# Sigmoid autoencoder on one core: the output leaves in transfers of two and three chunks in place of three and two

## The chip, the core and the metric
The kernel runs on one core of a Trainium2 chip. What counts is the device time in microseconds of one execution, the median of several runs. All data are 32-bit floats, inputs and outputs lie in the chip's memory (HBM).

## What is computed
```python
h = sigmoid(x @ w + b)          # x: 1024 x 10202, w: 10202 x 32, b: 32
y_pred = sigmoid(h @ w.T)       # y: 1024 x 10202
```
x is 41.8 MB and y is as large; w is 1.3 MB. x is read once, y is written once.

## The kernel before
**Tiles and chunks.** The 1024 rows are eight tiles (0 to 7) of 128 rows. The 10202 columns of a tile are five chunks (0 to 4) of 2048 columns (`CHUNK`; the last one has 2010 new columns). A chunk of one tile is 1024 KB, 8 KB for each of its 128 rows.

**The work of a chunk.** TensorE transposes the 16 blocks of a chunk of x (`turn`, L403), VectorE copies them out of the accumulator banks (L332), TensorE multiplies them with w and sums (`add`, L410). After the last chunk of a tile the sum is folded (`add_quarters`, L418) and ScalarE makes h of it (`hidden`, L290). In the same chunk steps TensorE also works on the tile before: it makes the logits of one chunk (`decode`, L428), and ScalarE takes the sigmoid of them in two halves of 1024 columns (`probs`, L277) into y_sb. So the logits of tile t come one chunk at a time while tile t+1 is turned. After the last tile is turned nothing is left but the decode steps: chunk 4 of tile 6, and the five chunks of tile 7, which use the work banks and the logit banks in turn.

**Loads.** x_sb and y_sb each have two halves, for even and odd tiles (`parity`). x of tile t+2 is loaded in two transfers on SyncE's queue (`load`, L168): chunks 0 to 2 (3072 KB) as soon as chunk 2 of tile t has been turned, chunks 3 and 4 (2029 KB) after chunk 4. `MOVES = [0, 3]` holds the first chunk of each. The first two tiles are loaded in smaller pieces at the start (L172, L190).

**Stores.** ScalarE's queue stores y (`store`). It is called from `probs`, behind the first half of the next chunk's sigmoid. Chunks 0 to 2 leave in one transfer after chunk 2, chunks 3 and 4 in one transfer after chunk 4, which is issued in chunk 0 of the next tile (L259). In tiles 0 and 6 (`ALONE`) chunk 0 leaves by itself (L250), and the first transfer holds chunks 1 and 2. In tiles 3 and 5 (`WIDE_TILES`) GpSimd's queue stores the 2010 columns that begin with chunk 3 (`WIDE_COLS`): 126 rows in one transfer (989.3 KB), the last two rows in another (L219), with a few tiny loads around them (L215); ScalarE's second transfer then has the rest, 1024 KB.

**What is waited for.** Before ScalarE writes the first chunk of a transfer's columns again, two tiles later, it waits for that transfer's semaphore (`stored`, and for GpSimd's columns `wide_stored` and `rest_stored`). A semaphore is complete only when all sixteen DMA engines have written their share; the 128 rows of a transfer are dealt out as eight rows to each engine, GpSimd's 126 rows as nine rows to each of fourteen. SyncE ends the program after it has waited for all stores (L199 to L202).

Of the kernel before, what the change touches and what calls it, by code (L numbers as in the profile page):

```python
# [5 lines left out]
def rec_autoencoder(nc: bass.Bass, x: bass.AP, w: bass.AP, b: bass.AP, y: bass.AP):  # L6
# [15 lines left out]
    ROWS, V = x.shape  # L22
# [9 lines left out]
    CHUNK = CHUNK_BLOCKS * P  # L32
    CHUNKS = ROUNDS // CHUNK_ROUNDS
# [3 lines left out]
    EVACS = 2  # L37
    WARM = 16
    MOVES = [0, 3]
    SECOND = [slice(0, 1), slice(1, 3), slice(3, 5)]  # L40
    W_FIRST = 2
    ALONE = [0, TILES - 2]
# [3 lines left out]
    WIDE_TILES = [3, 5]  # L46
    WIDE_ROWS = 126
    AHEAD = [5, 6]
    BETWEEN = [11, 10]
    WIDE_COLS = slice(MOVES[1] * CHUNK, V - CHUNK)  # L50
    HALF = (WIDE_COLS.stop - WIDE_COLS.start) // 2
    assert WIDE_COLS.start + 2 * HALF == WIDE_COLS.stop and WIDE_ROWS % 14 == 0
    assert all((AHEAD[n] + 14 + BETWEEN[n] + P - WIDE_ROWS) % 16 == 0 for n in range(2))
# [16 lines left out]
        start = min(c * CHUNK, V - CHUNK)  # L70
        return slice(start, start + CHUNK)

    def move_cols(k):

        return slice(MOVES[k] * CHUNK, V if k + 1 == len(MOVES) else MOVES[k + 1] * CHUNK)

    def move_stop(k):

        return CHUNKS if k + 1 == len(MOVES) else MOVES[k + 1]

    ctx = ExitStack()
    with ctx:
# [6 lines left out]
        def sem(name):  # L89
            return ctx.enter_context(nc.semaphore(name))  # L90
# [44 lines left out]
        probs_ready = sem("probs_ready")  # L135
# [3 lines left out]
        moved_between = [sem(f"moved_between{n}") for n in range(len(WIDE_TILES))]  # L139

        first_stored = {t: sem(f"first_stored{t}") for t in ALONE}
        stored = [sem(f"stored{i}") for i in range(2 * len(MOVES))]

        w_part = w_sb[:, 0:CHUNKS - 1, :, :].rearrange("p c m d -> p c (m d)")
        w_rows = w[0:(CHUNKS - 1) * CHUNK, :].rearrange("(c p m) d -> p c (m d)", c=CHUNKS - 1, p=P)
# [8 lines left out]
        def probs_done(t, c):  # L154

            return PROBS_FIRST + EVACS * (CHUNKS * t + c + 1)
# [47 lines left out]
        @block.gpsimd  # L204
        def _(pool):
            steps = [0]

            def step(ins):
                steps[0] += 1
                ins.then_inc(pool_step, 1)  # L210
                pool.wait_ge(pool_step, steps[0])

            def move_few(rows, col):

                return nc.gpsimd.dma_start(spare[0:rows, col:col + 8].rearrange("p (a b) -> p a b", b=4)[:, :, 0:2],  # L215
                                           x_tiles[0, 0:rows, 0:8].rearrange("p (a b) -> p a b", b=4)[:, :, 0:2])

            def store_rows(t, rows):
                return nc.gpsimd.dma_start(y_tiles[t, rows, WIDE_COLS], y_sb[rows, t % 2, WIDE_COLS],  # L219
                                           max_dma_last_dim=4 * HALF)  # L220

            step(nc.gpsimd.memset(ident[:, :], 0.0))
            nc.gpsimd.affine_select(out=ident[:, :], in_=ident[:, :], compare_op=ALU.not_equal, fill=1.0,  # L223
                                    base=0, pattern=[[-1, P]], channel_multiplier=1).then_inc(ident_ready, 1)
            nc.gpsimd.memset(bias_rows[:, :], 0.0).then_inc(bias_zeroed, 1)
            step(nc.gpsimd.memset(same_d[:, :], 0.0))
            for g in range(G):
                v = same_d[:, :].rearrange("p (g d) -> p g d", d=D)
                ins = nc.gpsimd.affine_select(out=v, in_=v, compare_op=ALU.not_equal, fill=1.0,  # L229
                                              base=-g * D, pattern=[[0, G], [-1, D]], channel_multiplier=1)  # L230
                if g < G - 1:
                    step(ins)
            ins.then_inc(consts_ready, 1)


            for n, t in enumerate(WIDE_TILES):
                move_few(AHEAD[n], 16 * n).then_inc(moved_ahead[n], 16)
                pool.wait_ge(probs_ready, probs_done(t, CHUNKS - 2))
                store_rows(t, slice(0, WIDE_ROWS)).then_inc(wide_stored[n], 16)
                move_few(BETWEEN[n], 16 * n + 8).then_inc(moved_between[n], 16)  # L240
                store_rows(t, slice(WIDE_ROWS, P)).then_inc(rest_stored[n], 16)

        @block.scalar
        def _(act):
            def store(t, parity, c):

                if t in ALONE and c == 0:
                    cols = chunk_cols(0)
                    act.wait_ge(probs_ready, probs_done(t, 0))
                    act.dma_start(y_tiles[t, :, cols], y_sb[:, parity, cols]).then_inc(first_stored[t], 16)  # L250
                for k in range(len(MOVES)):
                    if c + 1 == move_stop(k):
                        cols = move_cols(k)
                        if t in ALONE and cols.start == 0:
                            cols = slice(CHUNK, cols.stop)
                        if t in WIDE_TILES and cols.start == WIDE_COLS.start:
                            cols = slice(WIDE_COLS.stop, cols.stop)
                        act.wait_ge(probs_ready, probs_done(t, c))
                        act.dma_start(y_tiles[t, :, cols], y_sb[:, parity, cols]  # L259
                                      ).then_inc(stored[parity * len(MOVES) + k], 16)  # L260

            def probs(t, parity, c, uses, logits=logit_ps):
                if uses is not None and c in MOVES:
                    act.wait_ge(stored[parity * len(MOVES) + MOVES.index(c)], 16 * uses)
                    if t == 2 and c == 0:
                        act.wait_ge(first_stored[0], 16)
                    if t - 2 in WIDE_TILES and MOVES.index(c) == 1:
                        act.wait_ge(wide_stored[WIDE_TILES.index(t - 2)], 16)
                        act.wait_ge(rest_stored[WIDE_TILES.index(t - 2)], 16)
                act.wait_ge(logits_ready, CHUNKS * t + c + 1)  # L270
                cols = y_sb[:, parity, chunk_cols(c)].rearrange("p (g v) -> p g v", v=BANK)
                per = G // EVACS

                for n, e in enumerate((1, 0) if c == CHUNKS - 1 else (0, 1)):
                    if n and c == CHUNKS - 1:
                        act.wait_ge(probs_ready, probs_done(t, c - 1))
                    nc.scalar.activation(cols[:, e * per:(e + 1) * per, :],  # L277
                                         logits[:, e * per * BANK:(e + 1) * per * BANK].rearrange(
                                             "p (g v) -> p g v", v=BANK),
                                         ACT.Sigmoid).then_inc(probs_ready, 1)  # L280
                    if n == 0 and (uses is not None or c or parity):

                        if c:
                            store(t, parity, c - 1)
                        else:
                            store(t - 1, 1 - parity, CHUNKS - 1)

            def hidden(t, parity):
                act.wait_ge(sum_ready, t + 1)
                nc.scalar.activation(h_sb[:, parity, :], sum_ps[:, P:2 * P], ACT.Sigmoid,  # L290
                                     bias=bias[:, 0:1]).then_inc(h_ready, 1)

            def tile_step(t, parity, late_uses, uses):
                hidden(t - 1, 1 - parity)
                for c in range(CHUNKS):
                    if c == 0:
                        probs(t - 2, parity, CHUNKS - 1, late_uses)
                    else:
                        probs(t - 1, 1 - parity, c - 1, uses)


            act.wait_ge(bias_zeroed, 1)
            act.dma_start(bias_rows[0:P:D, :], bass.AP(tensor=b.tensor, offset=b.offset, ap=[[0, G], [1, D]])
                          ).then_inc(bias_loaded, 16)
            act.wait_ge(ident_ready, 1)
            nc.scalar.activation(warm[0:1, 0:1], ident[0:1, 0:1], ACT.Sigmoid).then_inc(h_ready, 1)  # L306
            nc.scalar.activation(warm[0:1, 1:2], ident[0:1, 0:1], ACT.Sigmoid).then_inc(probs_ready, PROBS_FIRST)
            act.wait_ge(bias_ready, 1)
            hidden(0, 0)
            for c in range(CHUNKS - 1):  # L310
                probs(0, 0, c, None)
            tile_step(2, 0, None, None)
            tile_step(3, 1, None, 1)
            for i in range((TILES - 4) // 2):
                tile_step(2 * i + 4, 0, i + 1, i + 1)
                tile_step(2 * i + 5, 1, i + 1, i + 2)
            last = (TILES - 1) % 2
            hidden(TILES - 1, last)
            probs(TILES - 2, 1 - last, CHUNKS - 1, TILES // 2 - 1)
            for c in range(CHUNKS):  # L320
                probs(TILES - 1, last, c, TILES // 2 - 1, logit_ps if c % 2 else work_ps)
            store(TILES - 1, last, CHUNKS - 1)
# [181 lines left out]
```

## Time and profile before

| | us |
|---|---|
| median of 3 runs | 208.17 |
| lowest and highest | 206.60, 208.32 |
| the profiled execution, whole | 207.49 |
| its span, first to last instruction | 205.7 |
| TensorE matmul busy | 179.9 (87%) |
| VectorE busy | 107.1 (52%) |
| ScalarE busy | 80.9 (39%) |
| share of the DMA engines' time that SyncE's queue (loads) takes | 49.8% |
| the same, ScalarE's queue (stores) | 45.5% |
| the same, GpSimd's queue | 2.8% |

The execution in the profile took 207.49 us, of which 205.7 are the span of its instructions. HBM reads are 43.10 MB and writes 41.79 MB, 413 GB/s over the span. In the chain that ended last, TensorE has 59% of the span, DMA 24%, ScalarE 5%. TensorE's matmuls waited for x by DMA five times, 7.0 us together, the longest 2.8 us. The time from the issue of a store to its landing is 7.4 to 29.0 us; the median is 23.1 us for the stores of 3072 KB and 20.0 us for those of 2029 KB.

### The profile page before, as it was taken

How to read it: one execution, taken by the hardware profiler on the slowest of the kernel's cores; microseconds unless marked ns; L12 is line 12 of the kernel's file. 1: busy time of each engine (PE TensorE's matmuls, PEld its weight loads, DVE VectorE, ACT ScalarE, POOL GpSimd, SP SyncE). 2: the span in 40 equal slices, each digit the busy share in tenths (PEclk: the TensorE clock that was granted, in tenths of full speed). 3: DMA queues.
4: the chain of work that ended last, by engine and by line, in shares of the span. 5: the costliest groups of instructions: out<-in, count | busy, mean ns of one | idle time of the engine just before them, and what ended most of it. 6: DMA issues, size and time to landing. Idle time of an engine off the chain costs nothing.

```text
span 205.7 us, 5503 instructions
## 1 busy us (share of the span) xinstructions
PE 179.9 (87%) x2272; PEld 129.9 (63%) x2272; DVE 107.1 (52%) x177; ACT 80.9 (39%) x91; POOL 7.2 (3%) x20
## 2 busy tenths in 40 slices
PE   7884999999999999999999999799996999968200
PEld 6764877677776777767777767577766776712000
DVE  0796996446665556654566545466643564400000
ACT  3000003354533465334553445525333433469800
POOL 5000000000000000000001300000003000000000
PEclk9999999999999999999999999999997999988855
DMA  6999999999999999999999999999999999998896
GB/s 221 421 405 433 438 432 449 380 438 435 418 431 445 420 454 408 421 442 447 420 419 436 430 421 434 410 374 452 435 428 417 418 411 423 387 427 379 363 423 287
DMA packets 6688, 85.00 MB, mean 413 GB/s; under 512 B 920, under 2 KB 920, under 8 KB 1944
## 3 DMA queue, kind: packets, MB, share of 16 engines
q1 hardware_dynamic: 3568, 43.10, 49.8%
q10 hardware_dynamic: 2600, 39.73, 45.5%
q0 software_dynamic: 512, 2.06, 2.8%
q8 instruction: 5, 0.08, 0.2%
q14 instruction: 3, 0.02, 0.0%
HBM read 43.10 MB, written 41.79 MB: 413 GB/s over the span
## 4 chain that ended last, share of the span: by engine, by line
PE 59%; DMA 24%; ACT 5%; issue 3%; DVE 2%; SPq 1%; ACTq 0%; DVEq 0%
PE work_ps L403 29%; DMA x_sb<-in_r_x_dram 24%; PE logit_ps L428 14%; PE work_ps L410 13%; ACT y_sb L277 4%; PE work_ps L418 1%; DVE turned L332 1%; PE work_ps L428 1%; SPq L172 1%; DVE w_cols L342 1%; SPq L184 0%; SPq L183 0%; SPq L181 0%; ACT h_sb L290 0%; DVE quarters L338 0%
## 5 line engine op out<-in xcount | busy, mean ns | idle before, releaser
L332 DVE COPY turned<-work_ps 128x512 f32<-128x512 f32 x160 | 99.5, 683 | 69.2 <-PE work_ps L403 69.0
L403 PEld LDWEIGHTS work_ps<-ident,x_sb 128*128 128x128 f32 x640 | 79.6, 196 | 33.3 <-issue 28.1
L403 PE MATMUL work_ps<-ident,x_sb 128*128 128x128 f32 x640 | 90.6, 291 | 7.2 <-DMA x_sb<-in_r_x_dram 7.0
L277 ACT ACTIVATE y_sb<-logit_ps 128x1024 f32<-128x1024 f32 x74 | 71.7, 1022 | 63.7 <-PE logit_ps L428 63.7
L428 PE MATMUL logit_ps<-w_cols,h_sb 32*128 32x512 f32 x296 | 43.1, 652 | 1.9 <-ACT y_sb L277 1.9
L410 PE MATMUL work_ps<-turned,w_sb 128*32 128x128 f32 x1280 | 43.2, 276 | 0.0
L410 PEld LDWEIGHTS work_ps<-turned,w_sb 128*32 128x32 f32 x1280 | 32.5, 109 | 5.6 <-issue 1.1
L290 ACT ACTIVATE h_sb<-work_ps,bias 128x128 f32<-128x128 f32 x8 | 2.9, 368 | 47.2 <-PE work_ps L418 47.2
L428 PEld LDWEIGHTS logit_ps<-w_cols,h_sb 32*128 32x128 f32 x296 | 11.8, 186 | 11.1 <-issue 6.7
L219 POOL DMA_DIRECT2D out_dram<-y_sb x4 | 2.7, 671 | 149.7 <-ACT y_sb L277 149.7
L418 PEld LDWEIGHTS work_ps<-quarters,same_d 128*128 128x128 f32 x16 | 2.4, 188 | 6.0 <-DVE quarters L338 5.2
L277 ACT ACTIVATE y_sb<-work_ps 128x1024 f32<-128x1024 f32 x6 | 5.9, 1051 | 0.3 <-PE work_ps L428 0.3
L428 PE MATMUL work_ps<-w_cols,h_sb 32*128 32x512 f32 x24 | 4.2, 770 | 1.4 <-ACT y_sb L277 0.9
L342 DVE STREAM_TRANSPOSE w_cols<-w_sb 128x512 f32<-128x512 f32 x5 | 5.2, 1031 | 0.4 <-DMA w_sb<-in_L_rec_w_dram 0.4
L464 PE MATMUL work_ps<-ident 128*128 128x128 f32 x16 | 3.7, 424 | 1.5 <-POOL ident L223 1.5
L418 PE MATMUL work_ps<-quarters,same_d 128*128 128x128 f32 x16 | 3.9, 326 | 0.4 <-DVE quarters L338 0.4
L464 PEld LDWEIGHTS work_ps<-ident 128*128 128x128 f32 x16 | 3.3, 228 | 1.5 <-POOL ident L223 1.5
L338 DVE COPY quarters<-work_ps 128x128 f32<-128x128 f32 x8 | 2.3, 292 | 3.0 <-PE work_ps L410 2.4
L428 PEld LDWEIGHTS work_ps<-w_cols,h_sb 32*128 32x128 f32 x24 | 1.0, 184 | 3.9 <-ACT y_sb L277 3.2
L215 POOL DMA_DIRECT2D spare<-in_r_x_dram x4 | 2.4, 592 | 0.3 <-issue 0.3
L306 ACT ACT_TABLE_LOAD x1 | 1.3, 1283 | 2.7 <-issue 2.7
L229 POOL TENSOR_SCALAR_AFFINE_SELECT same_d<-same_d 128x128 f32<-128x128 f32 x4 | 1.2, 308 | 0.6
(14 smaller groups left out, 2.3 us busy)
## 6 DMA issues: line engine op xcount, KB each, us to landing
x_sb<-in_r_x_dram SPq DMA_DIRECT2D x6, 3072.0 KB, 26.6
out_dram<-y_sb ACTq DMA_DIRECT2D x6, 3072.0 KB, 23.1
x_sb<-in_r_x_dram SPq DMA_DIRECT2D x7, 2029.0 KB, 26.8
out_dram<-y_sb ACTq DMA_DIRECT2D x6, 2029.0 KB, 20.0
x_sb<-in_r_x_dram SPq DMA_DIRECT2D x5, 1024.0 KB, 9.8
out_dram<-y_sb ACTq DMA_DIRECT2D x4, 1024.0 KB, 13.4
out_dram<-y_sb ACTq DMA_DIRECT2D x2, 2048.0 KB, 12.0
x_sb<-in_r_x_dram SPq DMA_DIRECT2D x1, 2048.0 KB, 22.3
```

What stands on the lines that cost most here:

```text
L215: return nc.gpsimd.dma_start(spare[0:rows, col:col + 8].rearrange("p (a b) -> p a b", b=4)[:, :, 0:2], x_tiles[0, 0:rows, 0:8].rearrange(" ...
L219: return nc.gpsimd.dma_start(y_tiles[t, rows, WIDE_COLS], y_sb[rows, t % 2, WIDE_COLS], max_dma_last_dim=4 * HALF)
L277: nc.scalar.activation(cols[:, e * per:(e + 1) * per, :], logits[:, e * per * BANK:(e + 1) * per * BANK].rearrange("p (g v) -> p g v", v=B ...
L290: nc.scalar.activation(h_sb[:, parity, :], sum_ps[:, P:2 * P], ACT.Sigmoid, bias=bias[:, 0:1]).then_inc(h_ready, 1)
L332: nc.vector.tensor_copy(turned[:, slot, :], bank[:, :]).then_inc(round_copied, 1)
L338: nc.vector.tensor_copy(quarters[:, :], sum_ps[:, 0:P]).then_inc(quarters_copied, 1)
L342: nc.vector.transpose(w_cols[:, c, :].rearrange("k (i m) -> k m i", i=D), w_sb[:, c, :, :]).then_inc(w_cols_ready, 1)
L403: ins = nc.tensor.transpose(bank[:, j * P:(j + 1) * P], blocks[:, m, :], ident[:, :])
L410: ins = nc.tensor.matmul(sum_ps[j * D:(j + 1) * D, 0:P], w_sb[:, c, r % CHUNK_ROUNDS * ROUND + j, :], turned[:, (parity * ROUNDS + r) % TU ...
L418: nc.tensor.matmul(sum_ps[:, P:2 * P], same_d[:, :], quarters[:, :], start=True, stop=True).then_inc(sum_ready, 1)
L428: ins = nc.tensor.matmul(logits[:, g * BANK:(g + 1) * BANK], h_sb[at, parity, :], w_cols[at, c, :], start=True, stop=True)
L464: nc.tensor.transpose(turn_ps[0][:, 0:P], ident[:, :], ident[:, :])
```

## The change
A second table, `Y_MOVES = [0, 2]`, takes the place of `MOVES` wherever y is meant. Loads of x keep `MOVES = [0, 3]`. Chunks 0 and 1 of a tile's y leave after chunk 1 (2048 KB), chunks 2 to 4 after chunk 4 (3053 KB). In tiles 0 and 6, the transfer behind chunk 0's holds chunk 1 alone. `WIDE_COLS` is again 2010 columns wide, but begins with chunk 2; GpSimd waits for chunk 2 in place of chunk 3, and ScalarE's second transfer of tiles 3 and 5 has 4096 columns in place of 2048. The wait for the second transfer stands in front of chunk 2 in place of chunk 3.

```diff
     MOVES = [0, 3]
+    Y_MOVES = [0, 2]
...
-    WIDE_COLS = slice(MOVES[1] * CHUNK, V - CHUNK)
+    WIDE_COLS = slice(Y_MOVES[1] * CHUNK, V - 2 * CHUNK)
...
-    def move_cols(k):
+    def move_cols(k, moves=MOVES):
...
-        return slice(MOVES[k] * CHUNK, V if k + 1 == len(MOVES) else MOVES[k + 1] * CHUNK)
+        return slice(moves[k] * CHUNK, V if k + 1 == len(moves) else moves[k + 1] * CHUNK)
...
-                pool.wait_ge(probs_ready, probs_done(t, CHUNKS - 2))
+                pool.wait_ge(probs_ready, probs_done(t, Y_MOVES[1]))
...
-                for k in range(len(MOVES)):
-                    if c + 1 == move_stop(k):
-                        cols = move_cols(k)
+                for k in range(len(Y_MOVES)):
+                    if c + 1 == move_stop(k, Y_MOVES):
+                        cols = move_cols(k, Y_MOVES)
...
-                if uses is not None and c in MOVES:
-                    act.wait_ge(stored[parity * len(MOVES) + MOVES.index(c)], 16 * uses)
+                if uses is not None and c in Y_MOVES:
+                    act.wait_ge(stored[parity * len(Y_MOVES) + Y_MOVES.index(c)], 16 * uses)
...
-                    if t - 2 in WIDE_TILES and MOVES.index(c) == 1:
+                    if t - 2 in WIDE_TILES and Y_MOVES.index(c) == 1:
```

The order of the instructions moves on ScalarE alone. The first place is tile 6, whose y is made while tile 7 is turned. Each ACTIVATE is half a chunk; L250 stores chunk 0, the L259 behind it is the first transfer, `stored0` and `stored1` are the first and second transfer of tile 4. Before:

```order
L277 ACTIVATE y_sb<-logit_ps 128x1024 [waits logits_ready,stored0]
L259 DMA out_dram<-y_sb 128x2048 [waits probs_ready]
L277 ACTIVATE y_sb<-logit_ps 128x1024
L277 ACTIVATE y_sb<-logit_ps 128x1024 [waits logits_ready]
L250 DMA out_dram<-y_sb 128x2048 [waits probs_ready]
L277 ACTIVATE y_sb<-logit_ps 128x1024
L277 ACTIVATE y_sb<-logit_ps 128x1024 [waits logits_ready]
L277 ACTIVATE y_sb<-logit_ps 128x1024
L277 ACTIVATE y_sb<-logit_ps 128x1024 [waits logits_ready,stored1]
L259 DMA out_dram<-y_sb 128x4096 [waits probs_ready]
```

Now (the lines of the changed kernel are one higher):

```order
L278 ACTIVATE y_sb<-logit_ps 128x1024 [waits logits_ready,stored0]
L260 DMA out_dram<-y_sb 128x4096 [waits probs_ready]
L278 ACTIVATE y_sb<-logit_ps 128x1024
L278 ACTIVATE y_sb<-logit_ps 128x1024 [waits logits_ready]
L251 DMA out_dram<-y_sb 128x2048 [waits probs_ready]
L278 ACTIVATE y_sb<-logit_ps 128x1024
L278 ACTIVATE y_sb<-logit_ps 128x1024 [waits logits_ready,stored1]
L260 DMA out_dram<-y_sb 128x2048 [waits probs_ready]
```

The transfer behind chunk 0's has moved up by one chunk and shrunk from 4096 columns to 2048, and the wait for `stored1` has moved up with it.

The second place is tile 7, the last one, from its chunk 1 to the end of the program. Before:

```order
L277 ACTIVATE y_sb<-logit_ps 128x1024 [waits logits_ready]
L277 ACTIVATE y_sb<-logit_ps 128x1024
L277 ACTIVATE y_sb<-work_ps 128x1024 [waits logits_ready]
L277 ACTIVATE y_sb<-work_ps 128x1024
L277 ACTIVATE y_sb<-logit_ps 128x1024 [waits rest_stored1,logits_ready,wide_stored1,stored3]
L259 DMA out_dram<-y_sb 128x6144 [waits probs_ready]
L277 ACTIVATE y_sb<-logit_ps 128x1024
L277 ACTIVATE y_sb<-work_ps 128x1024 [waits logits_ready]
L277 ACTIVATE y_sb<-work_ps 128x1024 [waits probs_ready]
L259 DMA out_dram<-y_sb 128x4058 [waits probs_ready]
```

Now:

```order
L278 ACTIVATE y_sb<-logit_ps 128x1024 [waits logits_ready]
L278 ACTIVATE y_sb<-logit_ps 128x1024
L278 ACTIVATE y_sb<-work_ps 128x1024 [waits rest_stored1,logits_ready,wide_stored1,stored3]
L260 DMA out_dram<-y_sb 128x4096 [waits probs_ready]
L278 ACTIVATE y_sb<-work_ps 128x1024
L278 ACTIVATE y_sb<-logit_ps 128x1024 [waits logits_ready]
L278 ACTIVATE y_sb<-logit_ps 128x1024
L278 ACTIVATE y_sb<-work_ps 128x1024 [waits logits_ready]
L278 ACTIVATE y_sb<-work_ps 128x1024 [waits probs_ready]
L260 DMA out_dram<-y_sb 128x6106 [waits probs_ready]
```

The first transfer leaves one chunk earlier with 4096 columns in place of 6144; the last one stays at the end and has 6106 columns in place of 4058.

## Rows read from the trace of the kernel before

**Rows 1.** Page: the span, TensorE's granted clock and DMA engines in 40 slices.
```profile
span 205.7 us, 5503 instructions
...
PEclk9999999999999999999999999999997999988855
DMA  6999999999999999999999999999999999998896
```

**Rows 2.** DMA view, 60 to 110 us: all packets.
```profile
DMA packets 1201, 21.55 MB, mean 431 GB/s; under 512 B 136, under 2 KB 136, under 8 KB 136
```

**Rows 3.** DMA view, 66 to 70.5 us: queue, packets, MB, share (q1 loads, q10 stores).
```profile
q1 hardware_dynamic: 55, 1.25, 64.3%
q10 hardware_dynamic: 49, 0.73, 38.0%
```

**Rows 4.** Timeline of TensorE: start, duration (us), instructions [idle before, releaser]; tile 7's chunks 0, 3.
```profile
156.28 3.63 PE L403 MATMUL work_ps<-ident,x_sb 128*128 128x128 f32 x16 [1.97 <-DMA x_sb<-in_r_x_dram]
...
170.69 2.21 PE L403 MATMUL work_ps<-ident,x_sb 128*128 128x128 f32 x16
```

**Rows 5.** SyncE's issues, tiles 4, 5, 7 (x2: both loads, last ends at start+duration).
```profile
56.73 8.78 SPq L168 DMA_DIRECT2D x_sb<-in_r_x_dram  x2
...
78.24 8.78 SPq L168 DMA_DIRECT2D x_sb<-in_r_x_dram  x2
...
121.30 8.78 SPq L168 DMA_DIRECT2D x_sb<-in_r_x_dram  x2
```

**Rows 6.** Issue to landing (us) of loads issued at 65.2, 78.2, 121.3 and 129.7.
```profile
x_sb<-in_r_x_dram SPq DMA_DIRECT2D x1, 2029.0 KB, 26.8
...
x_sb<-in_r_x_dram SPq DMA_DIRECT2D x1, 3072.0 KB, 27.7
...
x_sb<-in_r_x_dram SPq DMA_DIRECT2D x1, 3072.0 KB, 34.8
...
x_sb<-in_r_x_dram SPq DMA_DIRECT2D x1, 2029.0 KB, 37.8
```

**Rows 7.** Timeline of ScalarE's queue: the last four stores.
```profile
179.36 0.34 ACTq L259 DMA_DIRECT2D out_dram<-y_sb  x1
...
185.42 0.34 ACTq L259 DMA_DIRECT2D out_dram<-y_sb  x1
...
191.09 0.34 ACTq L259 DMA_DIRECT2D out_dram<-y_sb  x1
...
194.76 0.34 ACTq L259 DMA_DIRECT2D out_dram<-y_sb  x1
```

**Rows 8.** Issue to landing (us) of these four stores, in order.
```profile
out_dram<-y_sb ACTq DMA_DIRECT2D x1, 2048.0 KB, 8.6
...
out_dram<-y_sb ACTq DMA_DIRECT2D x1, 2029.0 KB, 7.4
...
out_dram<-y_sb ACTq DMA_DIRECT2D x1, 3072.0 KB, 9.0
...
out_dram<-y_sb ACTq DMA_DIRECT2D x1, 2029.0 KB, 10.2
```

**Rows 9.** DMA rate, 185.4 to 187.4 us in 40 slices of 50 ns.
```profile
GB/s 0 0 0 328 0 0 0 328 0 328 0 0 0 0 0 328 0 1948 974 1299 325 0 325 0 0 0 0 328 0 1948 974 974 649 0 325 0 0 0 0 0
```

**Rows 10.** Windows: busy of PE, PEld, DVE, ACT, POOL, clock, DMA share, GB/s.
```profile
185.00:186.00 1.00, 1.00 (x8) 0.52 (x8) 0.00 (x0) 0.72 (x2) 0.00 (x0) 0.50 0.36 148
```

**Rows 11.** GpSimd's store of tile 3 issued; its packets at 116.9 to 118 us.
```profile
112.50 0.77 POOL L219 DMA_DIRECT2D out_dram<-y_sb  x1 [107.99 <-ACT y_sb L277]
...
q0 software_dynamic: 9, 0.06, 13.9%
```

**Rows 12.** Tile 4's second store: issue, landing (27.6 us); ScalarE at tile 6's chunk 2.
```profile
141.78 0.34 ACTq L259 DMA_DIRECT2D out_dram<-y_sb  x1
...
out_dram<-y_sb ACTq DMA_DIRECT2D x1, 2029.0 KB, 27.6
...
175.05 1.94 ACT L277 ACTIVATE y_sb<-logit_ps 128x1024 f32<-128x1024 f32 x2 [2.29 <-PE logit_ps L428]
```

More of the change, by code:

```diff
@@ L71, in chunk_cols, with move_stop @@
         return slice(start, start + CHUNK)
-    def move_cols(k):
-        return slice(MOVES[k] * CHUNK, V if k + 1 == len(MOVES) else MOVES[k + 1] * CHUNK)
-    def move_stop(k):
-        return CHUNKS if k + 1 == len(MOVES) else MOVES[k + 1]
+    def move_cols(k, moves=MOVES):
+        return slice(moves[k] * CHUNK, V if k + 1 == len(moves) else moves[k + 1] * CHUNK)
+    def move_stop(k, moves=MOVES):
+        return CHUNKS if k + 1 == len(moves) else moves[k + 1]
     ctx = ExitStack()
@@ L141, in rec_autoencoder @@
         first_stored = {t: sem(f"first_stored{t}") for t in ALONE}
-        stored = [sem(f"stored{i}") for i in range(2 * len(MOVES))]
+        stored = [sem(f"stored{i}") for i in range(2 * len(Y_MOVES))]
         w_part = w_sb[:, 0:CHUNKS - 1, :, :].rearrange("p c m d -> p c (m d)")
@@ L259, in store @@
                         act.dma_start(y_tiles[t, :, cols], y_sb[:, parity, cols]
-                                      ).then_inc(stored[parity * len(MOVES) + k], 16)
+                                      ).then_inc(stored[parity * len(Y_MOVES) + k], 16)
             def probs(t, parity, c, uses, logits=logit_ps):
-                if uses is not None and c in MOVES:
-                    act.wait_ge(stored[parity * len(MOVES) + MOVES.index(c)], 16 * uses)
+                if uses is not None and c in Y_MOVES:
+                    act.wait_ge(stored[parity * len(Y_MOVES) + Y_MOVES.index(c)], 16 * uses)
                     if t == 2 and c == 0:
                         act.wait_ge(first_stored[0], 16)
-                    if t - 2 in WIDE_TILES and MOVES.index(c) == 1:
+                    if t - 2 in WIDE_TILES and Y_MOVES.index(c) == 1:
                         act.wait_ge(wide_stored[WIDE_TILES.index(t - 2)], 16)
```

## The prediction
> **What bounds the kernel now.** I read the page first, then the DMA view, then TensorE's timeline, then single issues with their landings.
>
> The page shows DMA engines that are full in all slices but the first and the last four, and a TensorE clock of 9 and more until one dip in slice 32 [rows 1]. From 60 to 110 us the engines move 431 GB/s [rows 2]; that is the rate I use throughout: 26.9 GB/s for each of the sixteen. 1024 KB (1.049 MB) take 2.43 us, 2029 KB 4.8 us, 3072 KB 7.3 us; on one engine a row of 24576 B takes 0.91 us, one of 16232 B 0.60 us, one of 8192 B 0.30 us.
>
> TensorE is busy for most of the span, but DMA decides at both places where time is lost. TensorE stood 1.97 us before it could turn chunk 0 of tile 7, because x had not landed, and then took 3.63 us over transposes that take 2.21 us for chunk 3 [rows 4]. The end hangs on the stores. The last four are issued at 179.36, 185.42, 191.09 and 194.76 [rows 7] and have landed with all sixteen shares after 8.6, 7.4, 9.0 and 10.2 us [rows 8]: at 188.0, 192.8, 200.1 and 205.0. The distances are 4.8 (2029 KB at the full rate: 4.8), 7.3 (3072 KB: 7.3) and 4.9 (2029 KB: 4.8). So **the engine that lands last never paused** between 188.0 and 205.0, nor since the load phase. The other engines did pause: from 185 to 186 the sixteen are busy to 0.36 [rows 10]. Their holes cost nothing, as the slowest engine has its own eight rows of each transfer still to write. The time is thus the work of one engine, as long as it never runs dry.
>
> **The change part by part.** *Bytes and descriptors.* Nothing is added or removed: each tile still has its rows in the same number of transfers, 16384 and 24424 B in place of 24576 and 16232 B. ScalarE issues as many DMAs as before, GpSimd as many of the same size. Cost on the full engine: nothing. The cover here is the engine itself, which has as much to do as before.
>
> *Order of the loads and stores.* From 66 to 70.5 us, loads of 24576 B rows and stores mostly of 16232 B rows share the engines: 55 packets against 49, but 1.25 MB against 0.73 MB [rows 3]. They take turns row by row, not byte by byte. Both queues are full from 40 us on, so the number of y rows that have been written when a given load lands stays as it is; what changes is how large they were. With rows of 16384 B in the first transfer and 24424 B in the second, each load lands with fewer y bytes ahead of it. How many: on the last engine, tile 4's second load lands at 65.2 + 26.8 = 92.0 and tile 5's first at 78.24 + 27.7 = 105.9 [rows 5, 6]. Of these 13.9 us the load's own eight rows take 7.3; the 6.6 left are eight y rows, so about six of 24576 B (5.5) and two of 16232 B (1.2). A first load thus lands when six rows of a first store have passed. Six rows with 8192 B less are 1.8 us. The ends are 0 (no row of that store has passed) and 2.4 (all eight); I take 1.8. Tile 7's first load landed at 121.30 + 34.8 = 156.1 [rows 5, 6] and should land at 154.3. TensorE would have been ready at 156.28 - 1.97 = 154.3 [rows 4]. So the whole of TensorE and ScalarE behind it comes 1.8 us sooner, and 3.2 us if the transposes then take 2.21 us in place of 3.63.
>
> The Trainium skill (DMA: Bandwidth & Descriptors, on queues and rings) says that an engine takes turns between queue rows at packet granularity, some 9 to 17 descriptors to a packet. By that rule all eight rows of a transfer would pass in one turn, and the gain on this load would be 0 or 2.4 us in place of 1.8; the packets of the trace, one for a row, speak for the smaller turn.
>
> *GpSimd's store.* It goes out one chunk sooner, 179.36 - 175.05 = 4.3 us [rows 7, 12]. For tile 3 it was issued at 112.50, and its packets are in the trace at 116.9 to 118 us [rows 11], over 4 us behind. Tile 5's will so come in some 4 us sooner than before, at about 157 us, behind tile 7's first load but in the midst of the second. That one landed at 129.7 + 37.8 = 167.5 and was turned at 170.69 [rows 5, 6, 4]. Nine packets of 8040 B on an engine are 2.7 us: it then lands between 166.9 (two smaller y rows less, none of the packets more) and 169.6 (all nine more). I take 168.2. TensorE wants it at 170.7 less 1.8 to 3.2, so it can hold TensorE back a little: from here on the gain is between 1.1 and 3.2 us, and I take 2.5.
>
> *The wait for the second store,* now ahead of chunk 2. Tile 4's second store landed at 141.78 + 27.6 = 169.4, ScalarE wrote chunk 2 of tile 6 at 175.05 [rows 12]. Even 2.5 us sooner, at 172.5, with the nine packets ahead (172.1), it has landed. No cost, but nearly no slack; if it is later, ScalarE only loses part of the 2.5.
>
> *The tail.* Before, the full engine finished chunks 1 and 2 of tile 6 at 188.0. Now only chunk 1 is there: it finishes 2.43 us sooner, at 185.5. The next store (chunks 2 to 4) is still issued in the next tile's chunk 0: 185.42 less 2.5 = 182.9. Rows begin to flow 0.9 us behind an issue: the burst starts at 185.4 + 17 x 0.05 = 186.25 in [rows 9], the issue was at 185.42. So data are there at 183.8, ahead of 185.5: no hole on that engine. It needs a gain of only 0.8 us (185.5 - 0.9 = 184.6 against 185.42). Then come 3053 + 2048 + 3053 = 8154 KB (8.35 MB) without a pause: 19.4 us, to 204.9, plus the 0.7 us from the last landing (205.0) to the end of the span (205.7). **Span 205.6 against 205.7.** The two transfers at the very end, smaller then larger, matter no more than their sum.
>
> The Trainium skill (same page, on the anatomy of a DMA) puts the fixed cost of a DMA at about 2.0 us, most of it the receipt at the end. Were all of it ahead of the data, the gain needed would be 1.9 in place of 0.8 us, and 2.5 would still do; the burst 0.9 us behind the issue shows that it is not.
>
> **The rivals.**
> *Slower: the tail runs dry.* Tile 6 now gives the engines 1024 KB in place of 2048 between 175 and 185 us. If TensorE gains nothing (queues share by bytes, or GpSimd's packets eat the gain), the store is issued at 185.42 and flows at 186.3 to 186.7, while the full engine is dry at 185.5: it waits 0.8 to 1.2 us, and the span is 206.5 to 206.9. It decides from a gain under 0.8 us; each further 1 us by which TensorE comes late costs 1 us. For it: holes of most engines at 185 us are in the profile already, and now they begin 2.4 us sooner. Against it: rows 3 and the 13.9 us.
> *Faster: the lag of the last engine goes.* Most engines are done at about 185.3 [rows 10], not at 188.0. If the new order deals the engines a more even share, they carry on from 185.3 - 2.4 = 182.9 with 19.4 us of work and 1.0 us to the end: 203.3, and 203.6 if the store comes at 185.42 - 3.2 + 0.9 = 183.1. That is 2.1 us off. Against it: the lag was not made in the tail, and nothing in the change takes rows from one engine.
> *The change does nothing to loads, but ScalarE waits* for tile 4's second store: at most the gain is lost, which is the first rival's price again.
>
> **The numbers.** The sum is against the profiled execution: 207.49 - 0.1 = 207.4 us. The median of the runs shown is 208.17, 0.7 above it, so I forecast **208.1 us**. Forecast (no change): 0.68. Tail runs dry: 0.20, at 208.9 to 209.3, and to 210.3 if TensorE is 1 us late as well. Last engine's lag goes: 0.12, at 206.1 to 207.4. The range, with the scatter of the three runs (206.6 to 208.3), is 206.4 to 209.8. Within 1% (2.1 us, about what a measurement of this kernel can tell from no change) lie the forecast and most of both rivals: 0.81. Faster by more: 0.09; slower by more: 0.10.
>
> **What would show it.** Right: TensorE's wait ahead of tile 7's chunk 0 ends near 154 in place of 156.3, the store of tile 6's chunks 2 to 4 is issued at 182 to 184, the last three stores land at distances of 4.8 and 7.3 us, and the last one at 205. The holes in the DMA slices come at 183 in place of 185. Wrong: tile 7's first load still lands at 156 (then not rows, but bytes are shared); or its second load lands past 170; or the last stores land at once on all engines, with a hole ahead (then the tail was dry); or ScalarE's sigmoid of chunk 2 waits for a landing.

## The result: 0.4% slower, where no change was forecast

| | before | changed |
|---|---|---|
| median of 20 runs each, us | 207.25 | 208.10 |
| lowest and highest, us | 206.46, 209.23 | 207.06, 209.51 |
| profiled execution, us | 207.49 | 208.05 |
| its span, us | 205.7 | 206.2 |

The ratio is 1.0042, with a 95% interval of 1.0022 to 1.0062. It lies inside the 1% that the prediction called no change, but the interval leaves no change out. (The three runs that the prediction had gave 208.17 for before; with twenty the median is 207.25.) That the forecast, 208.1 us, is the measured median is luck: it was added up on a median that stood 0.9 us too high, and this is as large as the loss that the forecast did not have. Every ratio here is of executions in the faster of two states in which this kernel is found; the traced execution with tiles 0 to 5 changed was in the slower one, so its trace is left aside.

The page of the changed kernel, lines that answer to [rows 1]:

```profile
span 206.2 us, 5503 instructions
...
PEclk9998899999999999999999999999999999999755
DMA  6999999999999999999999999999999999999993
```

The dip of the clock in slice 31 (the prediction calls it slice 32) and the holes of slices 37 and 38 are gone. A dip in slices 4 and 5 is new: from 20 to 25 us TensorE, busy all the time, was granted 0.74 of its clock, a mix of the two levels (2.4 and 1.2 GHz), where it had 1.00 before. What TensorE did ahead of tile 7's chunk 0 (its timeline; last in brackets the idle time and its releaser), and how long the two loads of tile 7, issued at 122.56 and 131.0, took to land:

```profile
155.12 2.30 PE L404 MATMUL work_ps<-ident,x_sb 128*128 128x128 f32 x16 [0.65 <-DMA x_sb<-in_r_x_dram]
...
x_sb<-in_r_x_dram SPq DMA_DIRECT2D x1, 3072.0 KB, 32.3
...
x_sb<-in_r_x_dram SPq DMA_DIRECT2D x1, 2029.0 KB, 35.0
```

The two loads were issued at 121.3 and 129.7 before, 1.3 us sooner. The first load lands at 154.9 in place of 156.1, the second at 166.0 in place of 167.5. TensorE waits 0.65 us in place of 1.97, and the transposes take 2.30 us in place of 3.63 [rows 4]. All work behind it comes 2.8 us sooner. So the stores of the tail are issued (timeline of ScalarE's queue) and land (issue to landing, us) as follows:

```profile
172.63 0.34 ACTq L260 DMA_DIRECT2D out_dram<-y_sb  x1
182.59 0.34 ACTq L260 DMA_DIRECT2D out_dram<-y_sb  x1
186.25 0.34 ACTq L260 DMA_DIRECT2D out_dram<-y_sb  x1
191.75 0.34 ACTq L260 DMA_DIRECT2D out_dram<-y_sb  x1
...
out_dram<-y_sb ACTq DMA_DIRECT2D x1, 1024.0 KB, 13.4
...
out_dram<-y_sb ACTq DMA_DIRECT2D x1, 3053.0 KB, 10.8
...
out_dram<-y_sb ACTq DMA_DIRECT2D x1, 2048.0 KB, 12.1
...
out_dram<-y_sb ACTq DMA_DIRECT2D x1, 3053.0 KB, 13.8
```

They land at 186.0, 193.4, 198.4 and 205.6. The distances, 7.4, 5.0 and 7.2 us, are the bare times of 3053, 2048 and 3053 KB at 431 GB/s (7.25, 4.9, 7.25): the last engine never paused, as forecast. But it starts the tail at 186.0, not at 185.5, and so the program ends 0.5 us later than before. The DMA share in the last microseconds tells whose time that is. The kernel before (windows; the last two columns are the busy share of the sixteen engines and GB/s):

```profile
203.00:204.00 1.00, 0.00 (x0) 0.00 (x0) 0.00 (x0) 0.00 (x0) 0.00 (x0) 0.50 0.83 357
204.00:205.00 1.00, 0.00 (x0) 0.00 (x0) 0.00 (x0) 0.00 (x0) 0.00 (x0) 0.50 0.01 0
```

The changed kernel:

```profile
202.00:203.00 1.00, 0.00 (x0) 0.00 (x0) 0.00 (x0) 0.00 (x0) 0.00 (x0) 0.50 0.74 318
203.00:204.00 1.00, 0.00 (x0) 0.00 (x0) 0.00 (x0) 0.00 (x0) 0.00 (x0) 0.50 0.12 49
204.00:205.00 1.00, 0.00 (x0) 0.00 (x0) 0.00 (x0) 0.00 (x0) 0.00 (x0) 0.50 0.06 24
```

A share of 0.06 is one engine of sixteen. Before, most engines still had work until 204; they had paused in the tail and the last one had not. Now nearly all are done 1 us sooner, but two go on, and then one alone, whose share lands at 205.6. Most engines have gained; the kernel's time is the last one's. The pause of the others is still there, but shorter and 3 us sooner, too short to show in the slices of the page (0.65 here, where the kernel before had 0.36 from 185 to 186):

```profile
182.00:183.00 1.00, 0.39 (x4) 0.31 (x8) 0.00 (x0) 1.00 (x2) 0.00 (x0) 1.00 0.65 270
```

### The profile page after: what moved, and what is told of

The parts are those of the page before. It is cut to its first block, busy times and chain, and to the rows that moved or that the text cites. A ratio compares the mean times of both kernels' runs of the same rounds, so it can differ in the third digit from the quotient of the medians.

```text
span 206.2 us, 5503 instructions
## 1 busy us (share of the span) xinstructions
PE 178.1 (86%) x2272; PEld 129.2 (63%) x2272; DVE 107.1 (52%) x177; ACT 80.8 (39%) x91; POOL 7.2 (3%) x20
## 4 chain that ended last, share of the span: by engine, by line
PE 60%; DMA 22%; ACT 6%; issue 2%; SPq 2%; DVE 1%; DVEq 0%
PE work_ps L404 30%; DMA x_sb<-in_r_x_dram 22%; PE work_ps L411 14%; PE logit_ps L429 14%; ACT y_sb L278 5%; PE work_ps L419 1%; DVE turned L333 1%; SPq L173 1%; DVE w_cols L343 0%; SPq L184 0%; SPq L185 0%; SPq L182 0%; ACT h_sb L291 0%; DVE quarters L339 0%; DVE bias L367 0%
## 5 line engine op out<-in xcount | busy, mean ns | idle before, releaser
L404 PEld LDWEIGHTS work_ps<-ident,x_sb 128*128 128x128 f32 x640 | 78.6, 195 | 31.1 <-issue 25.8
L404 PE MATMUL work_ps<-ident,x_sb 128*128 128x128 f32 x640 | 89.5, 289 | 4.9 <-DMA x_sb<-in_r_x_dram 4.8
L429 PE MATMUL logit_ps<-w_cols,h_sb 32*128 32x512 f32 x296 | 42.2, 640 | 2.4 <-ACT y_sb L278 2.4
L411 PE MATMUL work_ps<-turned,w_sb 128*32 128x128 f32 x1280 | 44.1, 279 | 0.0
L411 PEld LDWEIGHTS work_ps<-turned,w_sb 128*32 128x32 f32 x1280 | 33.1, 111 | 5.8 <-issue 1.1
L429 PE MATMUL work_ps<-w_cols,h_sb 32*128 32x512 f32 x24 | 3.4, 638 | 1.9 <-ACT y_sb L278 1.4
## 6 DMA issues: line engine op xcount, KB each, us to landing
x_sb<-in_r_x_dram SPq DMA_DIRECT2D x6, 3072.0 KB, 24.4
```

Source lines behind the costliest of these rows:

```text
L404: ins = nc.tensor.transpose(bank[:, j * P:(j + 1) * P], blocks[:, m, :], ident[:, :])
L411: ins = nc.tensor.matmul(sum_ps[j * D:(j + 1) * D, 0:P], w_sb[:, c, r % CHUNK_ROUNDS * ROUND + j, :], turned[:, (parity * ROUNDS + r) % TU ...
L429: ins = nc.tensor.matmul(logits[:, g * BANK:(g + 1) * BANK], h_sb[at, parity, :], w_cols[at, c, :], start=True, stop=True)
```

## The experiments

In all but one of them a table with one entry for each tile takes the place of `Y_MOVES`; so one tile's y can leave as two and three chunks while another's leaves as three and two. GpSimd's columns follow the table of tiles 3 and 5:

```diff
+    Y_MOVES = [[0, 2] if t in (3, 5) else [0, 3] for t in range(TILES)]
...
+    def wide_cols(t):
+        return slice(Y_MOVES[t][1] * CHUNK, Y_MOVES[t][1] * CHUNK + 2 * HALF)
...
-                if uses is not None and c in MOVES:
-                    act.wait_ge(stored[parity * len(MOVES) + MOVES.index(c)], 16 * uses)
+                if uses is not None and c in Y_MOVES[t - 2]:
+                    act.wait_ge(stored[parity * len(MOVES) + Y_MOVES[t - 2].index(c)], 16 * uses)
```

Each was timed in turns with the kernel before on the same chip, twelve times (six in the last three rows; the second row is the result above, with twenty). All ratios are to the kernel before. The last four columns come from one traced execution of each kernel: its time; when the last engine has written its share of tile 6's chunk 0; "rate", what the DMA engines moved from 115 to 140 us, the stretch in which tile 3's packets of GpSimd move; and the share of the engines' time that GpSimd's queue took over the whole span.

| tiles with two and three | ratio | 95% interval | traced, us | landing, us | rate, GB/s | GpSimd's share |
|---|---|---|---|---|---|---|
| none (kernel before) | 1 | | 207.49 | 183.0 | 413 | 2.8% |
| all (changed kernel) | 1.0042 | 1.0022 to 1.0062 | 208.05 | 183.6 | 418 | 2.7% |
| all, run again | 1.0055 | 1.0029 to 1.0081 | 209.54 | 185.1 | 417 | 2.8% |
| 3, 5 | 0.9967 | 0.9942 to 0.9991 | 206.25 | 181.8 | 432 | 2.5% |
| 3, 5, run again | 0.9966 | 0.9944 to 0.9987 | 206.34 | 181.9 | 428 | 2.5% |
| 3, 5, GpSimd issued late | 0.9978 | 0.9956 to 1.0000 | 206.34 | 181.9 | 434 | 2.6% |
| 0, 3, 5 | 0.9979 | 0.9945 to 1.0013 | 206.72 | 182.2 | 425 | 2.5% |
| 1, 3, 5 | 0.9998 | 0.9968 to 1.0027 | 206.49 | 182.0 | 426 | 2.6% |
| 3, 5, 6, 7 | 0.9994 | 0.9969 to 1.0018 | 206.42 | 182.0 | 432 | 2.5% |
| 2 to 5 | 0.9979 | 0.9957 to 1.0002 | 207.19 | 182.7 | 425 | 2.6% |
| 1 to 7 | 1.0010 | 0.9985 to 1.0035 | 208.77 | 184.3 | 420 | 2.7% |
| 0 to 5 | 1.0051 | 1.0022 to 1.0081 | not used | | | |
| 0, 1, 3, 5, 6, 7 | 1.0066 | 1.0034 to 1.0098 | 207.17 | 182.7 | 426 | 2.6% |
| 6, 7 | 1.0023 | 0.9994 to 1.0052 | 208.51 | 182.9 | 416 | 2.7% |
| 2, 4 | 1.0038 | 1.0013 to 1.0064 | 208.55 | 184.1 | 410 | 2.9% |
| 0, 1, 2, 4, 6, 7 | 1.0084 | 1.0056 to 1.0113 | 209.45 | 184.9 | 414 | 2.8% |
| none, no store by GpSimd | 1.0111 | 1.0075 to 1.0146 | 209.79 | 185.4 | 430 | none |
| all, no store by GpSimd | 1.0110 | 1.0075 to 1.0144 | 209.50 | 185.1 | 431 | none |

Three things stand in these columns. First, time less landing is 24.4 to 24.5 us in every row but that of tiles 6 and 7 alone (25.6): what sets these executions apart is made before the landing at 182 to 185 us, and the tail adds the same to all of them. Second, among the kernels with GpSimd's stores, every traced execution of up to 207.2 us has a rate of 425 or more and a GpSimd share of 2.6% or less, for the same packets and bytes, and every one of 207.49 us and more has 420 or less and 2.7% or more. Third, one kernel scatters by more than these differences: the changed kernel was traced at 208.05 and at 209.54 us, and with tiles 0, 1, 3, 5, 6 and 7 the traced execution took 207.17 where the median of the fast ones is above 208. A rate or a landing thus tells of its own execution; the ratios tell of the kernel.

**The tail alone**, `t in (6, 7)`. 

> Only tiles 6 and 7 send y as two and three chunks; tiles 0 to 5 and GpSimd's columns are as before. Theory A (the loss was made ahead of the tail: the last DMA engine falls further behind the others, 0.6 us more by the landing of tile 6's chunk 0): the order ahead of tile 6 is the old one, so that part of the loss is gone. But tile 7's first load then lands at 156 as before, the store of tile 6's chunks 2 to 4 is issued at 185.4, and the full engine has been dry since 185.5 at the latest: a hole of 0.8 to 1.2 us on it, span 206.5 to 206.9, ratio 1.004 to 1.006 by way of the hole, with the last two distances between landings at 4.9 and 7.3 us and the landing of tile 6's chunk 0 at 183.0. Theory B (the whole loss of the change lies in the tail itself, in its larger last transfers): ratio 1.004 without such a hole.

The ratio, 1.0023 (0.9994 to 1.0052), is below the forecast 1.004 to 1.006 and too near 1 to decide. The trace does: the span is 206.7 us, in the forecast 206.5 to 206.9, and the hole is there. ScalarE's queue and the landings:

```profile
175.04 0.34 ACTq L264 DMA_DIRECT2D out_dram<-y_sb  x1
185.12 0.34 ACTq L264 DMA_DIRECT2D out_dram<-y_sb  x1
...
out_dram<-y_sb ACTq DMA_DIRECT2D x1, 1024.0 KB, 10.4
...
out_dram<-y_sb ACTq DMA_DIRECT2D x1, 3053.0 KB, 8.7
```

Chunk 1 of tile 6 has landed on the last engine at 185.4, but the next store lands at 193.8, 8.4 us later, where its bytes take 7.25: that engine stood 1.1 us. The other fifteen ran dry too. From 184.8 to 185.95 us no packet begins (DMA rate, 184.8 to 186.8 us in 40 slices of 50 ns; below it the windows, with the share of the sixteen engines next to last):

```profile
GB/s 0 0 0 0 0 0 0 0 0 0 0 0 0 0 0 0 0 0 0 0 0 0 0 3419 1954 1954 488 0 0 0 0 0 0 0 0 0 0 0 0 0
```

```profile
185.00:186.00 1.00, 0.85 (x8) 0.31 (x8) 0.00 (x0) 1.00 (x3) 0.00 (x0) 1.00 0.40 171
186.00:187.00 1.00, 0.31 (x8) 0.03 (x4) 0.00 (x0) 1.00 (x3) 0.00 (x0) 1.00 1.33 562
```

So the prediction's first rival was real where TensorE gains nothing, and its size was right. In the whole change the store of tile 6's chunks 2 to 4 is issued at 182.59, 2.8 us sooner than the 185.42 of the kernel before, which covered it.

**The body alone**, `t in (0, 1, 2, 3, 4, 5)`. 

> Tiles 0 to 5 send y as two and three chunks, GpSimd's columns are the third chunk's; tiles 6 and 7 are as before. Theory A (the last engine's greater lag is made ahead of the tail): the loss stays, ratio 1.003 to 1.006, last landing of tile 6's chunk 0 near 183.6. Theory B (the tail's larger last transfers): ratio 1.000, or under 1 by up to 0.5% since TensorE comes 2.8 us sooner and the tail is the old one.

1.0051 (1.0022 to 1.0081) with the old tail: the loss is made ahead of the tail. Theory A holds by the ratio, B falls; no trace used here shows the landing near 183.6.

**Only the tiles that GpSimd helps with**, `t in (3, 5)`. 

> Only tiles 3 and 5, where GpSimd stores, send y as two and three chunks with GpSimd's columns the third chunk's; all others three and two. Theory A1 (GpSimd's packets, 4 us sooner, make the last engine's lag): ratio 1.003 to 1.006. Theory A2 (the row sizes of the other tiles' stores make it) and theory B (the tail): 1.000. Tile 7's first load should land at 156 as before, since it meets tile 4's old first store.

0.9967 (0.9942 to 0.9991): theory A1 falls, and this part of the change is a gain, which no theory had forecast. The first load of tile 7 misses its forecast too: it lands at 153.0 in place of 156, and TensorE waits for x at no place from 140 us on. The page gives GpSimd's queue, with the same packets and bytes, less of the engines' time. The kernel before (queue, packets, MB, share):

```profile
q0 software_dynamic: 512, 2.06, 2.8%
```

Tiles 3 and 5 changed, with the stretch from 115 to 140 us (DMA view) below it:

```profile
q0 software_dynamic: 512, 2.06, 2.5%
...
DMA packets 842, 10.81 MB, mean 432 GB/s; under 512 B 190, under 2 KB 190, under 8 KB 309
...
q0 software_dynamic: 245, 0.96, 9.4%
```

The kernel before in the same stretch:

```profile
DMA packets 786, 10.32 MB, mean 413 GB/s; under 512 B 176, under 2 KB 176, under 8 KB 304
...
q0 software_dynamic: 244, 1.03, 11.4%
```

For GpSimd's 1.03 MB the engines needed 11.4% of their time in that stretch, for 0.96 MB in the new order 9.4%: 11.1% and 9.8% for each MB. And all packets together moved at 413 and at 432 GB/s. Over 25 us that is 25 x 19 / 431 = 1.1 us of the engines' time, by estimate. In the kernel before, the last engine had chunks 1 and 2 of tile 6 at 188.0; here they are there at 186.7, and the span is 204.4 us.

**All tiles but those**, `t in (0, 1, 2, 4, 6, 7)`. 

> All tiles but 3 and 5 send y as two and three chunks; tiles 3 and 5 and GpSimd's columns are as before. Theory A1 (GpSimd's sooner packets): ratio 1.000. Theory A2 (row sizes) and theory B (tail): 1.003 to 1.006. Tile 7's first load should land 1 to 2 us sooner than 156, at 154 to 155, as with the whole change.

1.0084 (1.0056 to 1.0113): the loss sits here, larger than in the whole change, whose 1.0042 is near 1.0084 less the gain of 0.33%. Theory A1 falls again; A2's and B's 1.003 to 1.006 is too little. The first load of tile 7 lands at 154.6, as forecast. The rate stays at 414 GB/s, and in the traced execution the last engine is 1.5 us further behind than in that of the whole change: it has tile 6's chunk 1, issued at 172.25, after 15.2 us at 187.5, where the whole change has it at 186.0. The share of the engines at the end shows the tail of a few of them:

```profile
203.00:204.00 1.00, 0.00 (x0) 0.00 (x0) 0.00 (x0) 0.00 (x0) 0.00 (x0) 0.50 0.23 98
204.00:205.00 1.00, 0.00 (x0) 0.00 (x0) 0.00 (x0) 0.00 (x0) 0.00 (x0) 0.50 0.12 49
205.00:206.00 1.00, 0.00 (x0) 0.00 (x0) 0.00 (x0) 0.00 (x0) 0.00 (x0) 0.50 0.06 24
```

Four engines, then two, then one.

**Without GpSimd's stores**, `WIDE_TILES = []`, with the old and with the new order in all tiles. 

> GpSimd stores nothing; ScalarE's queue sends every tile as three and two chunks. It is the base for the next run. Theory C (row order costs only by way of GpSimd's packets: while they move, packets of the store queues take up to 1.5 us too long, and the order of the other stores sets how often): rate near 430 GB/s from 115 to 175 us where the kernel before has 382 from 130 to 140. The last engine's lag is then not evened out by GpSimd's fourteen engines, so the time itself may be 0.99 to 1.01 of before.

> GpSimd stores nothing; ScalarE's queue sends every tile as two and three chunks. Theory C: the same ratio as the run with three and two, within 0.3%. Theory A2 (the row sizes in ScalarE's queue cost by themselves): slower than that run by 0.4 to 0.8%.

1.0111 (1.0075 to 1.0146) and 1.0110 (1.0075 to 1.0144): the two orders cost the same, to a hundredth of a per cent between the medians (209.53 and 209.51 us). The ratio itself is just above the 0.99 to 1.01 that was forecast for the first. Theory A2 falls: without GpSimd's stores the row sizes in ScalarE's queue show no cost. The twelve times of these two kernels lie within 0.8 us (209.10 to 209.84), the 23 of the kernel before beside them within 2.3 (206.10 to 208.40): most of the scatter is absent without GpSimd's stores. The rates, 430 and 431 GB/s, show no slow stretch (windows, 115 to 140 us; the old order first, then, from the other kernel, the new one):

```profile
115.00:140.00 25.00, 25.00 (x335) 18.03 (x333) 15.20 (x25) 11.81 (x14) 0.00 (x0) 1.00 1.00 430
```

```profile
115.00:140.00 25.00, 25.00 (x324) 18.18 (x320) 14.51 (x24) 12.16 (x14) 0.00 (x0) 1.00 1.01 431
```

Both are 1.1% slower than the kernel before all the same, and the end of the one with the old order shows where it goes:

```profile
201.00:202.00 1.00, 0.00 (x0) 0.00 (x0) 0.00 (x0) 0.00 (x0) 0.00 (x0) 0.50 0.63 268
202.00:203.00 1.00, 0.00 (x0) 0.00 (x0) 0.00 (x0) 0.00 (x0) 0.00 (x0) 0.50 0.08 32
203.00:204.00 1.00, 0.00 (x0) 0.00 (x0) 0.00 (x0) 0.00 (x0) 0.00 (x0) 0.50 0.04 16
204.00:205.00 1.00, 0.00 (x0) 0.00 (x0) 0.00 (x0) 0.00 (x0) 0.00 (x0) 0.50 0.08 32
205.00:206.00 1.00, 0.00 (x0) 0.00 (x0) 0.00 (x0) 0.00 (x0) 0.00 (x0) 0.50 0.08 32
206.00:207.00 1.00, 0.00 (x0) 0.00 (x0) 0.00 (x0) 0.00 (x0) 0.00 (x0) 0.50 0.04 16
```

Some 15 of the sixteen have nothing to do from 202 us on, and about one works alone for 5 us. So an engine lags without any of GpSimd's packets. That GpSimd's fourteen-engine stores help in the kernel before by taking rows off the ones that lag fits this and is not shown: the views do not tell which engine a packet is on. The Trainium skill (DMA: Bandwidth & Descriptors, on latency and other measured facts) says that DMA engines 7 and 15 are usually slower, and gives as a best guess the rings of descriptors for GpSimd's queue. Here about one engine works alone at the end for 5 us where that queue carries nothing, so its descriptors do not make this lag; whether it is one of those two engines, no run here shows.

**GpSimd late**: as with tiles 3 and 5 alone, and

```diff
-                pool.wait_ge(probs_ready, probs_done(t, Y_MOVES[t][1]))
+                pool.wait_ge(probs_ready, probs_done(t, CHUNKS - 2))
```

> As the run in which only tiles 3 and 5 changed, but GpSimd starts its store behind chunk 3, as in the kernel before, though its columns are chunk 2's. Theory D (the gain of 0.3% there comes from GpSimd's earlier start, which takes its packets out of the time of its own tile's store on ScalarE's queue): the gain goes, ratio 1.000, with a slow stretch near 130 to 140 us as before. Theory E (it comes from the even row sizes, 16384 and 16384 B in place of 24576 and 8192 B, in those tiles): the ratio stays at 0.996 to 0.998.

0.9978 (0.9956 to 1.0000), in theory E's range, with theory D's 1.000 at the edge of the interval. The trace speaks for theory E: GpSimd's store of tile 3 is issued at 112.36 us (112.50 before, 109.35 with tiles 3 and 5 alone), and the rate is 434 GB/s all the same, so the slow stretch did not come back. The gain is more from the even rows than from the time.

**Tiles 3 and 5 again.** 

> The run in which only tiles 3 and 5 changed, once more: 0.996 to 0.998 if its gain was real, 1.000 if it was scatter.

0.9966 (0.9944 to 0.9987): the gain is real, and this version is faster than the kernel before and than the changed one.

**Which of the other tiles costs.** The first suspects are those whose second stores of 24424 B rows pass beside GpSimd's packets, 2 and 4. 

> Tiles 2 to 5 send y as two and three chunks (GpSimd's columns in tiles 3 and 5 are the third chunk's), the others three and two. Theory F (GpSimd's packets are slow where rows of 24 KB pass beside them on ScalarE's queue; tiles 2 and 4 now put their 24424 B rows there): the gain of the run with tiles 3 and 5 alone (0.9966) is lost, ratio 1.002 to 1.008, rate from 115 to 140 us near 415 GB/s. Rival G (the loss comes from the order in tiles 0, 1, 6 and 7, by the start or the tail): 0.996 to 0.998 and 428 to 432 GB/s.

> Tiles 0, 1, 3, 5, 6 and 7 send y as two and three chunks, tiles 2 and 4, whose second stores pass beside GpSimd's packets, three and two. Theory F: 0.995 to 0.999, rate from 115 to 140 us 428 to 432 GB/s. Rival G: 1.004 to 1.008.

> Only tiles 2 and 4 send y as two and three chunks; tiles 3 and 5 and GpSimd's columns are as before. Theory F: the loss of the run in which all tiles but 3 and 5 changed (1.008) is here nearly whole, 1.004 to 1.009, and 410 to 415 GB/s from 115 to 140 us. Rival G: 1.000.

0.9979 (0.9957 to 1.0002), 1.0066 (1.0034 to 1.0098) and 1.0038 (1.0013 to 1.0064). Theory F falls with the first two: with 2 and 4 in the new order the gain is nearly all kept, and it is lost without them. Only the third went its way, and only in part. It goes against rival G, which the first two had borne out in their ratios: tiles 2 and 4 alone cost 0.38%. So the loss is in neither group alone.

**The whole change again.** 

> The changed kernel once more: 1.002 to 1.006 if its loss was real, with 415 to 420 GB/s from 115 to 140 us; 1.000 if it was scatter.

1.0055 (1.0029 to 1.0081), 417 GB/s: the loss is real.

Then the others one by one. 

> Tiles 0, 3 and 5 send y as two and three chunks, the others three and two. Theory H (the loss comes from tile 0, whose chunk 1 leaves alone and whose chunks 2 to 4 leave as one: this sets the phase of the two queues against each other on each engine for the rest of the run): 1.002 to 1.006. Theory I (tile 1): 0.996 to 0.998. Theory J (the tail): 0.996 to 0.998.

> Tiles 1, 3 and 5 send y as two and three chunks. Theory H (tile 0): 0.996 to 0.998. Theory I (tile 1): 1.002 to 1.006. Theory J (tail): 0.996 to 0.998.

> Tiles 3, 5, 6 and 7 send y as two and three chunks. Theories H and I (tile 0 or 1): 0.996 to 0.998, as TensorE comes as soon as in the run with tiles 3 and 5 alone (store of tile 6's second transfer issued near 182) and so leaves no hole in the tail. Theory J (tail): 1.000 or more.

> The whole change, but tile 0 sends y as before (chunk 0, chunks 1 and 2, chunks 3 and 4). Theory H (tile 0): the loss is gone, 0.996 to 0.999. Theories I and J: 1.003 to 1.006 as with the whole change.

0.9979 (0.9945 to 1.0013), 0.9998 (0.9968 to 1.0027), 0.9994 (0.9969 to 1.0018), 1.0010 (0.9985 to 1.0035). Theories H and I put 1.002 to 1.006 on tile 0 and on tile 1 and got less, though the interval of tile 1 reaches 1.0027. Theory J's 1.000 lies within the interval of tiles 3, 5, 6 and 7, but their traced execution lost nothing in the tail (landing at 182.0, end as early behind it as in the others). The last run came between the forecasts of H and of I and J. No single tile is shown to carry the loss. On top of 0.9967, tile 0 costs 0.12%, tile 1 0.31%, the tail 0.27%, tiles 2 and 4 0.12%, each within the intervals. Together they make 0.9967 + 0.0082 = 1.0049, and the whole change measured 1.0042 and 1.0055. But this sum is no proof that small parts add up: the same parts give 1.0037 for tiles 0, 1, 3, 5, 6 and 7, where 1.0066 was measured (1.0034 at least), 1.0037 for tiles 1 to 7, where it was 1.0010 (1.0035 at most), and 1.0012 for tiles 2 and 4, where it was 1.0038 (1.0013 at least).

## Why the prediction missed, point by point

**What bounds the kernel: right.** The end is the work of the DMA engine that lands last. In every trace it ran without a pause from tile 6's chunk 0 on (each distance between landings is within 0.2 us of the bytes at 431 GB/s), but for the one where a hole had been forecast.

**The loads come sooner: the number came, the reason is not borne out.** 1.8 us were forecast for tile 7's first load, 1.2 came (154.9 for 156.1), within the ends 0 and 2.4. The gain behind it was to be 1.1 to 3.2 us, 2.5 was taken; the store of tile 6 was issued 2.8 us sooner. As forecast, that gained nothing in time. But in the second trace of the same kernel the load lands at 155.8, 0.3 us sooner, and the store is issued at 184.14, 1.3 us sooner. And with tiles 3 and 5 alone, where tile 4's first store has its old rows, it lands at 153.0. What parts the traces better than the order is the start. Where the clock dips in slices 4 and 5 (eight traces, the changed kernel's first among them), tile 7's first load is issued at 122.4 to 123.6 and lands at 151.9 to 154.9. Where it does not (the other nine that are used), it is issued at 121.1 to 121.4 and lands at 154.9 to 156.8. How much of the 1.2 us comes from the order of the rows is open. That the number came so near is in part luck.

**GpSimd's store and the loads: half right.** Its packets did not hold TensorE back: the second load, forecast for 168.2 and for 166.9 at the soonest, landed at 166.0. The prediction counted their bytes and what they put ahead of a load, and stopped there.

**The wait for the second store: right.** Tile 4's second store landed at 170.9; ScalarE began tile 6's chunk 2 at 172.61 and had waited for TensorE's logits.

**The tail: right in its mechanism**, 0.5 us off in its start. The hole of the last engine did not come, and with tiles 6 and 7 alone, where nothing covers it, it came with 1.1 us. The pause of the other engines came at 182 us, near the forecast 183.

**The step that failed is the first and shortest one**: *"Cost on the full engine: nothing. The cover here is the engine itself, which has as much to do as before."* The bytes and the descriptors are the same; the time is not: the term put at nothing measured 0.42% and 0.55%, some 0.9 to 1.1 us. In the traces it shows in the last engine: 183.6 us in place of 183.0 at the landing of tile 6's chunk 0 (168.33 + 15.3 against 170.83 + 12.2), 185.1 in the second trace, 205.6 in place of 205.0 at the end. It was seen only with GpSimd's stores: without them the two orders cost the same. The kernel before gave a warning. The prediction took 431 GB/s from 60 to 110 us [rows 2], where GpSimd stores nothing, and used it "throughout"; from 115 to 140 us the same trace has 413. A resource that is full has a rate as well as a load, and the rate had to be read where the change moves things. That row would not have given the loss, though: in the changed kernel the same stretch has 418, more than before, and its last engine is later. The two parts of the change have opposite signs: the part that moves GpSimd gained 0.33%, the other part lost 0.84%.

**The rivals.** Slower was the right side, by another way than the one I priced: not a hole in the tail but a last engine that lags more. The second rival had the right quantity, the last engine's lag. In the whole change it grew; with tiles 3 and 5 alone it shrank, and chunk 0 of tile 6 landed at 181.8 in place of 183.0. "Nothing in the change takes rows from one engine" was true and did not settle it.

**What stays open.** Shown is that the order costs nothing that can be seen where GpSimd stores nothing, that the new order in tiles 3 and 5 is a gain, with no slow stretch at 115 to 140 us in three traces, and that the new order in the other tiles costs more than that. Not shown is how the other tiles' loss divides among them, nor by what the order in tiles that do not meet GpSimd's packets, as 0 and 1, acts on them. It may set how far the two queues are apart on each engine when GpSimd's packets come; no run here measures that, and the runs without GpSimd, whose end is one lagging engine, would hide a small cost. Not shown either is why one kernel's executions lie up to 3 us apart.

## What to carry to other kernels

Where a full DMA engine sets the time, compare the last engine, not the mean of sixteen: the share in the last microseconds (0.12, 0.06) and the distances between landings show it. Read the rate in the stretch that the change touches; "the same bytes and descriptors" is no bound on the time while a third queue shares the engines. Set a traced execution beside the median of its kernel before its rate is taken for the kernel's. And take a change apart by tile before it is judged: one part of this one was a gain of 0.33%, hidden by the other part.

## What I had not expected of the hardware

- While GpSimd's store moves beside full load and store queues, all queues together can be slower: 413 GB/s in the kernel before against 431 where GpSimd stores nothing. With even rows of 16384 B in ScalarE's stores of the same tile it was 432. GpSimd's queue takes 2.5 to 2.9% of the engines' time for the same packets and bytes, and the slower executions are those with 2.7% and more.
- With equal rows for all engines, about one works alone for 5 us at the end (share 0.04 to 0.08 from 202 to 207 us), and that the others are done sooner does not help it.
- Shared engines take turns by row: 55 and 49 packets with 1.25 and 0.73 MB [rows 3]. So the queue with the larger rows gets more of the bytes.
